# Idle products on TensorE between the sums of a graph layer's edge chunks

### Which function is being tuned?

```python
x = x + gnn(layernorm(x), edge_index, edge_attr_2, W_forward, W_reverse, attn_forward)
x = x + ffn(layernorm(x)[None], gate_w, gate_b, w1, b1, w2, b2, gamma, beta)[0]

# gnn
messages = (h @ W_forward.T)[src] * direction[:, 0:1] + (h @ W_reverse.T)[src] * direction[:, 1:2]
scores = leaky_relu(messages @ attn_forward[0].T, 0.2)
exp_scores = exp(scores - scores.max(axis=0))
sum_exp = segment_sum(exp_scores, dst)
norm = exp_scores / (sum_exp[dst] + 1e-10)
outs = [segment_sum(messages * norm[:, hd:hd + 1], dst) for hd in range(4)]

# ffn
topk_vals, topk_idx = top_k(x @ gate_w + gate_b, 2)
h = relu(einsum('bsh,ehf->bsef', x, w1) + b1)
expert_out = einsum('bsef,efh->bseh', h, w2) + b2
y = x + sum(softmax(topk_vals)[..., None] * take_along_axis(expert_out, topk_idx), axis=2)
return layernorm(y) * gamma + beta
```

### What was edited?

After the sums of a chunk (and the sums of its extra windows, if it has any) TensorE waits until VectorE has added the sums of the chunk before, and then runs 30 float32 products of the 128 x 128 identity with 128 columns of ones into the bank of that other chunk. No one reads their results; the sums of the next chunk overwrite them. This holds for every chunk, the last one too.

```diff
+KEEP_ON = 30
...
                             sum_units(pe, p_x[:, :], v, hot_ex_x[:, :, :, :], 1).then_inc(x_summed, 1)
                         pe.nop()
+                    stay_warm(c, v)
+
+                def stay_warm(c, v):
+
+                    after(pe, added, UPC * c)
+                    for _ in range(KEEP_ON):
+                        pe.matmul(p_win[:, 1 - v, 0:P], ident[:, :], ones[:, :], start=True, stop=True)
                 chunks(pe, begin, step)
```

### Where does the old version spend its time?

The page is one execution under the profiler, slowest core; times in us unless marked ns, Lnnn a source line. Parts: engine busy times, 40 slices in busy tenths (PEclk is TensorE's granted clock), DMA queues, the critical chain, the costliest instruction groups (busy, mean ns, idle before and its releaser), DMA issues.

```text
span 2693.0 us, 40172 instructions
## 1 busy us (share of the span) xinstructions
PE 946.1 (35%) x6713; PEld 856.4 (32%) x6714; DVE 1162.1 (43%) x4390; ACT 753.5 (28%) x2786; POOL 1788.9 (66%) x1915
## 2 busy tenths in 40 slices
PE   7321122112211221222122212221226729999980
PEld 6211111111111111111111111111115628888870
DVE  6533333333333333333333333333336836666657
ACT  3222222222222222222222222222225514444435
POOL 4777777777777777777777777777773744333326
PEclk9555555555555555555555555555555569999995
DMA  6222222222222222222222222222221486555647
GB/s 191 57 56 56 56 56 56 56 56 56 56 56 56 56 56 56 56 56 56 56 56 56 56 56 56 56 56 56 56 55 41 138 280 203 201 199 186 202 164 267
DMA packets 176364, 249.38 MB, mean 93 GB/s; under 512 B 62615, under 2 KB 117976, under 8 KB 176069
## 3 DMA queue, kind: packets, MB, share of 16 engines
q0 software_dynamic: 59872, 135.05, 18.6%
q1 hardware_dynamic: 116452, 113.92, 13.5%
HBM read 211.00 MB, written 38.69 MB: 93 GB/s over the span
## 4 chain that ended last, share of the span: by engine, by line
POOL 53%; issue 22%; DVE 10%; DVEq 4%; PE 4%; DMA 3%; SPq 2%; ACT 1%; POOLq 1%; ACTq 0%
POOL rows L217 53%; DVEq L1415 3%; DVE p_y L1622 1%; SPq L991 1%; PE p_h L1558 1%; DVE hid_t L1594 1%; DVE second L1602 1%; PE p_y L1568 1%; DVE back L1607 1%; DVE first_w L1615 1%; DMA token_rows<-in_x 1%; DMA out<-shared 1%; DMA node_table<-rows 1%; DVE attn L1200 0%; ACT staged L1051 0%
## 5 line engine op out<-in xcount | busy, mean ns | idle before, releaser
L217 POOL DMA_INDIRECT rows<-node_table,index x1568 | 1479.7, 944 | 515.3 <-issue 477.6
L713 PE MATMUL p_win<-hot_ex,msg 128*65 128x64 f32 x3136 | 393.7, 319 | 1550.0 <-DVE hot_ex L826 1161.9
L713 PEld LDWEIGHTS p_win<-hot_ex,msg 128*65 128x65 f32 x3136 | 359.6, 229 | 1584.0 <-issue 1179.8
L748 ACT ACTIVATE p_part<-rows,attr_all 128x64 f32<-128x64 f32 x1568 | 388.4, 299 | 1482.6 <-DMA rows<-node_table,index 1482.6
L795 DVE TENSOR_TENSOR part<-rows,p_attr 128x544 f32<-128x544 f32 x196 | 141.3, 721 | 848.7 <-DMA rows<-node_table,index 847.1
L788 DVE TENSOR_TENSOR shared<-shared,p_win 65x64 f32 x784 | 171.0, 218 | 407.1 <-issue 309.9
L1424 POOL DMA_INDIRECT expert_rows<-ys,back x104 | 102.0, 981 | 289.3 <-DVE ys L1627 219.3
L1558 PE MATMUL p_h<-xt,shared 128*128 128x128 f32 x1664 | 209.6, 280 | 6.8 <-ACT xt L1500 5.4
L1558 PEld LDWEIGHTS p_h<-xt,shared 128*128 128x128 f32 x1664 | 198.4, 193 | 29.6 <-ACT xt L1500 26.9
L1568 PE MATMUL p_y<-shared,hid_t 128*128 x832 | 196.9, 379 | 0.9 <-issue 0.9
L1568 PEld LDWEIGHTS p_y<-shared,hid_t 128*128 128x128 f32 x832 | 150.0, 190 | 17.4 <-issue 1.3
(11 more groups left out here) (228 smaller groups left out, 1220.9 us busy)
## 6 DMA issues: line engine op xcount, KB each, us to landing
shared<-in_w SPq DMA_DIRECT2D x120, 512.0 KB, 4.7
rows<-node_table,index POOLq DMA_INDIRECT x1568, 2.5
xs<-dispatched SPq DMA_DIRECT2D x104, 129.5 KB, 3.4
shared<-expert_rows SPq DMA_DIRECT2D x12, 896.0 KB, 7.6
token_rows<-in_x SPq DMA_DIRECT2D x7, 768.0 KB, 9.2
out<-shared SPq DMA_DIRECT2D x6, 896.0 KB, 6.9
index<-in_src SPq DMA_DIRECT2D x196, 4.0 KB, 1.5
node_table<-rows SPq DMA_DIRECT2D x7, 408.0 KB, 2.9
```

What stands on the lines that cost most here:

```text
L217: pool.indirect_dma_start(out=rows[:, s, k, :], out_offset=None, in_=table, in_offset=bass.IndirectOffsetOnAxis(ap=index[:, s, k:k + 1], a ...
L713: last = pe.matmul(psum[0:MSG, u * HEADS * W:(u + 1) * HEADS * W], msg[:, v, k, :], weighted[:, k, :, :].rearrange("p h w -> p (h w)"), st ...
L748: last = act.activation(p_part[:, v, k, :], rows[:, s, k, COLS:COLS + HD], ACT.Copy, scale=attr_all[:, 1, ds(c * K + k, 1)])
```

### How fast was the old version?

| what | value |
|---|---|
| median of 3 runs | 2694.79 us (2694.39 to 2696.95) |
| the profiled execution: its time, its span | 2695.4 us, 2693.0 us |
| busy: PE, PEld, DVE, ACT, POOL | 946.1, 856.4, 1162.1, 753.5, 1788.9 us |
| chain that ended last, by engine | POOL 53%, issue 22%, DVE 10%, PE 4% |
| of it the gathers (line 217) | 53% of the span |
| mean granted TensorE clock | 0.586 of full speed |
| last gather of the edge stage issued | 2016.83 us after the span's start |

### What did the forecast say?

GpSimd's gathers were taken to bound the edge loop, so no gain there; a hand-over nearly 8 us late, less 1 to 4 us returned in the node stage, gave about +5 us net: 2699.5 us, range 2692 to 2705.

### What happened to the run time?

About level: a run takes 0.22% more time than it did.

| kernel | median us | range us | runs | ratio to before (95% interval) |
|---|---|---|---|---|
| before | 2696.24 | 2692.62 to 2699.79 | 31 | |
| after | 2701.54 | 2698.85 to 2704.19 | 31 | 1.0022 (1.0016 to 1.0027) |

What follows compares the result with a forecast made beforehand.

Steps and rivals of the forecast that it cites:

- The loop stays with GpSimd: Edge loop: GpSimd's gathers keep the pace, sums plus products take 8.3 us of 10 at full clock, gain nothing.
- The clock falls in the loop and comes back: Edge loop: if the clock falls, TensorE falls behind, has no gap left, and the clock returns.
- The hand-over: From edge loop to node stage: gate sums wait behind the last 30 products, nearly 8 us late.
- What comes back in the node stage: Node stage, first group: starting on a full clock returns 1 to 4 us of some 9 us of TensorE work.
- strongest way to slower: After the hand-over: the clock falls at once and nothing comes back, 2702.5 us; no separate chance given.
- within 0.2%: Whole kernel: time stays within 0.2% of before, chance 0.47.
- slower: Whole kernel: the change makes it slower, chance 0.41.

### Why was the prediction right on the cause, and where its sizes were off?

**The main cause.** The 5.3 us are lost in one place, the hand-over from the edge loop to the node stage: TensorE's first task of the node stage, the column sums of the gate's weights, stands in program order behind the 30 idle products of the last chunk. In the trace after it began at 2037.92 us where it had begun at 2029.72, and VectorE waited 6.62 us for it. With the products kept in the loop and left out behind the last chunk alone the kernel took 2697.26 us, not to be told from before (ratio 1.0004, 0.9995 to 1.0013, which leaves the loop 3.5 us at most, and its gathers took 944 ns as before); with products behind the last chunk alone it took 2702.91 us (ratio 1.0026, 1.0016 to 1.0036); with 60 instead of 30 there it took 2708.59 us. The Trainium skill, "TensorE: Matmul & The Clock Gate", section "Step-by-step: what each phase is for", says that TensorE may pull a weight load ahead but that "The MATMULs themselves stay in program order"; the trace agrees, the gate sums starting as the 60 records end.

**The loop stays with GpSimd: right.** The prediction held that sums and products fit into a chunk's 10 us at full clock and that faster sums gain nothing. After, the sums took 1.13 us instead of 2, the products 6.92 us, 2.02 us were left, and the gathers kept their pace (944 ns in the mean with the products in the loop alone, and 944 ns before).

**The clock falls in the loop and comes back: right.** It was said that a fall would close TensorE's gap and so undo itself. Windows of after around such a fall (length, busy us and instructions of PE, PEld, DVE, ACT, POOL, then granted clock, DMA share, GB/s):

```profile
1042.00:1044.00 2.00, 1.70 (x16) 1.50 (x14) 0.65 (x3) 0.29 (x2) 1.39 (x3) 1.00 0.13 35
1044.00:1046.00 2.00, 0.24 (x3) 0.27 (x4) 1.51 (x4) 0.00 (x0) 1.51 (x2) 0.96 0.25 70
1046.00:1048.00 2.00, 2.00 (x18) 2.00 (x17) 0.00 (x0) 0.00 (x0) 1.57 (x2) 0.50 0.25 67
1048.00:1050.00 2.00, 2.00 (x15) 2.00 (x14) 0.00 (x0) 0.01 (x1) 1.39 (x3) 0.69 0.15 37
1050.00:1052.00 2.00, 2.00 (x21) 2.00 (x20) 1.31 (x5) 2.00 (x9) 1.70 (x2) 1.00 0.33 72
```

The clock fell just after the chunk's sums had begun at 1045.76 us, TensorE worked on without a pause, and by 1050 us the clock was back at 1.00; the next chunk's sums started after 0.45 us of idle time instead of 2.0, and nothing else moved.

**The hand-over: right in kind, too large by some 1.5 us.** Expected was a gate step nearly 8 us late. Counted from the last gather of each trace, VectorE centred the gate's weights 6.32 us later than before. Three terms were too large. A record (one of the two matmul records of a float32 product) was put at 122 ns at full clock and took 6.92 us / 60 = 115 ns. The last sums were put wholly at half clock, 2.0 us, and took 1.74 us; and the clock was put to be full again 4.8 us after they began, and was after 3.7 us. Windows of after, with the fall and the rise inside them:

```profile
2028.00:2029.00 1.00, 0.41 (x6) 0.44 (x7) 0.49 (x1) 0.00 (x0) 0.00 (x0) 0.94 0.00 0
2032.00:2033.00 1.00, 1.00 (x9) 1.00 (x9) 0.00 (x0) 0.00 (x0) 0.89 (x7) 0.85 0.00 0
```

The sums began at 2028.59 us and the clock fell 0.3 us later. That was not so in every execution: with the products kept in the loop and none behind it, and with 60 behind it, the last sums took 1.99 us.

**What comes back in the node stage: wrong, this is the step that failed.** The prediction gave the node stage 1 to 4 us back from a clock that starts full. Counted from the last gather, the delay was 6.32 us at the gate weights and 5.70 us at the end of the stage: 0.6 us came back. It did so in the first steps, and most of it not by the clock. VectorE's reduction of the head maxima, the step that follows, in before and in after:

```profile
2031.92 0.28 DVE L1171 TENSOR_REDUCE top<-p_l 4x1 f32<-4x128 f32 x1 [0.37 <-PE p_l L1103]
...
2038.59 0.28 DVE L1179 TENSOR_REDUCE top<-p_l 4x1 f32<-4x128 f32 x1
```

Before, it came 0.54 us after the gate weights, for TensorE's product of the maxima had to wait until VectorE had them; after, they had long been there and it came 0.12 us behind. That is 0.4 us. The other 0.2 us came in the next product, of which a full clock made 0.38 us instead of 0.58. From the gate weights to the biases it took 110.31 us before, 109.69 after, and 109.67 both with products behind the last chunk alone and with 60 there: no more came back in any of them. Windows of after behind the products:

```profile
2041.00:2042.00 1.00, 0.73 (x8) 0.46 (x7) 0.10 (x1) 1.00 (x3) 0.00 (x0) 1.00 0.00 0
2042.00:2043.00 1.00, 0.12 (x1) 0.13 (x2) 0.93 (x4) 0.84 (x2) 0.00 (x0) 0.77 0.00 0
2043.00:2044.00 1.00, 1.00 (x10) 1.00 (x11) 1.00 (x4) 0.00 (x0) 0.00 (x0) 0.50 0.00 0
```

The clock was full for only some 4.5 us more, and in them other engines set TensorE's pace. Its first long piece, 16 records of transposes from 2039.82, took 1.98 us at full clock, and 2.01 us at half clock before. Weight loads of after there, with what ended the idle time before them, ScalarE's copies that they wait for, and the weight loads of before:

```profile
2040.29 0.33 PEld L1121 LDWEIGHTS p_g<-ident,staged 65*128 65x128 f32 x4 [0.16 <-ACT staged L1059]
2040.81 0.32 PEld L1121 LDWEIGHTS p_g<-ident,staged 65*128 65x128 f32 x4 [0.19 <-ACT staged L1059]
...
2039.11 3.73 ACT L1059 ACTIVATE staged<-shared 65x512 f32<-65x512 f32 x7
...
2033.35 1.82 PEld L1113 LDWEIGHTS p_g<-ident,staged 65*128 65x128 f32 x16
```

After, each set of four comes 0.52 us behind the one before, the pace of ScalarE's seven copies (3.73 us). Before, TensorE at half clock loaded all 16 without a gap in 1.82 us: it just kept ScalarE's pace, and a faster clock found nothing to gain. When TensorE's own pieces came to bound the stage, the clock was at 0.50 again.

**The sum.** A net loss of 4.7 us was predicted (2699.5 from the 2694.8 measured by then) and 5.3 us measured (2701.5 from 2696.2). A hand-over 1.5 us too large and a return 0.4 to 3.4 us too large offset each other, so that the total came this close is in part luck. In kind, what happened is what the prediction called its strongest way to slower, nothing coming back; its 2702.5 us held the hand-over that was too large. Between its two likeliest outcomes, within 0.2% (0.47) and slower (0.41), the measurement does not decide: the loss is 0.22%, and its interval, 0.16 to 0.27%, holds 0.2%.

Whether a clock held full through the node stage would shorten it was not tried.

### What carries over to other kernels?

Idle work that keeps an engine's clock up is paid where the engine's next real task stands behind it in program order and is due before it ends, so look at the last turn of the loop first: here one set of products out of 196 cost everything, and the other 195 cost nothing that could be measured and brought nothing. Before paying for a faster engine, find what that engine waits for in the stage that is to profit; here 16 records of transposes took 1.98 us at full clock and 2.01 us at half, because ScalarE, which fed them, was no faster.

### What did the runs show of the hardware that was not expected?

The clock's fall did not keep a fixed distance from the engine's last work. In the loop it stayed at 1.00 over an idle gap of 2.02 us (before the sums at 1005.75 us) and fell just behind one of 2.07 us (before those at 1045.76 us, which then took 1.92 us); at the hand-over TensorE was idle for 4.81 us, and the clock was 1.00 through all of it and fell 0.3 us into the sums. And TensorE can show as busy in the profile and stay at the lower of its two clock levels. This window of the node stage in after holds transposes and small products in turn:

```profile
2043.00:2054.00 11.00, 10.95 (x63) 10.54 (x64) 7.51 (x29) 4.61 (x11) 0.00 (x0) 0.50 0.00 0
```

TensorE was busy for 10.95 of the 11 us, and the granted clock was 0.50.
